# The adjacency cast to bf16 by GpSimd's transfers and turned into masks by VectorE in place, in a two-layer graph attention kernel

**Profiler page.** One profiled execution on the slowest core, in us unless ns is written; L12 is line 12 of the kernel. 1 busy time (PEld: TensorE's weight loads), 2 busy tenths in 40 slices (PEclk: granted clock), 3 DMA queues, 4 the chain that ended last, 5 costly groups with the idle time before them and its releaser, 6 DMA issues.

```text
span 873.3 us, 26949 instructions
## 1 busy us (share of the span) xinstructions
PE 746.5 (85%) x11504; PEld 371.9 (43%) x11504; DVE 679.1 (78%) x1092; ACT 662.8 (76%) x798; POOL 115.8 (13%) x93
## 2 busy tenths in 40 slices
PE   6377978879988899789988899889998899988982
PEld 4122333335633365234543356233653346434862
DVE  3367877797768987799769997689877987789484
ACT  4499998887778976898678986789778986897120
POOL 4000100030002120022001120120200220121040
PEclk9599999998999999999999999999999999999997
DMA  5556124521235132332335024341324322101001
GB/s 163 121 168 145 32 102 134 127 32 50 90 118 112 30 101 92 124 74 62 110 104 131 14 86 133 99 99 39 110 78 138 56 70 78 50 2 51 2 12 40
DMA packets 41983, 73.75 MB, mean 84 GB/s; under 512 B 3073, under 2 KB 20226, under 8 KB 41858
## 3 DMA queue, kind: packets, MB, share of 16 engines
q1 hardware_dynamic: 41858, 71.97, 30.1%
HBM read 55.05 MB, written 16.91 MB: 82 GB/s over the span
## 4 chain that ended last, share of the span: by engine, by line
PE 52%; ACT 22%; issue 14%; DVE 10%; ACTq 1%; POOL 0%; DVEq 0%; POOLq 0%
ACT weights L664 16%; PE acc L495 13%; PE slot L541 11%; PE slot L453 9%; DVE weights L877 5%; PE slot L465 4%; PE slot L552 3%; DVE atts L921 2%; PE slot L590 2%; PE slot L612 2%; PE slot L566 2%; ACT atts L699 1%; ACT hst L742 1%; ACT mask L672 1%; PE slot L596 1%
## 5 line engine op out<-in xcount | busy, mean ns | idle before, releaser
L664 ACT ACTIVATE weights<-slot 128x1024 f32<-128x1024 f32 x504 | 484.1, 1039 | 80.0 <-PE slot L453 55.8
L877 DVE SCALAR_TENSOR_TENSOR weights<-mask,weights 128x1024 f32<-128x1024 bf16 x336 | 405.9, 1246 | 67.4 <-ACT weights L664 61.4
L495 PE MATMUL acc<-weights,vst 64*17 64x512 f32 x4096 | 290.4, 603 | 1.6 <-ACT weights L664 1.1
L453 PE MATMUL slot<-qst,kst 49*32 49x512 f16 x4096 | 221.9, 393 | 79.4 <-DVE atts L921 24.5
L453 PEld LDWEIGHTS slot<-qst,kst 49*32 49x32 f16 x4096 | 65.3, 91 | 245.9 <-ACT weights L664 91.5
L541 PEld LDWEIGHTS slot<-hst,atts 128*128 128x128 f32 x896 | 104.3, 191 | 35.5 <-issue 20.9
L465 PE MATMUL slot<-mask,same 64*32 64x512 bf16 x1344 | 116.1, 392 | 0.6 <-ACT mask L672 0.6
L541 PE MATMUL slot<-hst,atts 128*128 128x129 f32 x896 | 113.8, 280 | 3.0 <-DVE turn L934 2.9
L814 POOL TENSOR_TENSOR rstd<-vareps,exponent 128x4 f32<-128x4 f32 (+1 forms) x24 | 38.7, 1614 | 467.2 <-DVE vareps L948 467.2
L894 DVE SCALAR_TENSOR_TENSOR atts<-turn,hst,mask 128x1024 f32<-128x1024 f32 x64 | 82.5, 1313 | 2.5 <-ACT turn L751 2.2
L495 PEld LDWEIGHTS acc<-weights,vst 64*17 64x17 f32 x4096 | 66.7, 94 | 25.8 <-PE acc L495 4.8
(11 more groups left out here) (126 smaller groups left out, 582.6 us busy)
## 6 DMA issues: line engine op xcount, KB each, us to landing
raw<-in_adjT SPq DMA_DIRECT2D x64, 512.0 KB, 3.6
q_scratch<-atts SPq DMA_DIRECT2D x24, 256.0 KB
k_scratch<-atts SPq DMA_DIRECT2D x24, 256.0 KB
qst<-q_scratch SPq DMA_DIRECT2D x16, 384.0 KB
kst<-k_scratch SPq DMA_DIRECT2D x16, 384.0 KB
xT_sb<-in_xT SPq DMA_DIRECT2D x8, 512.0 KB, 4.6
x_sb<-in_x SPq DMA_DIRECT2D x8, 512.0 KB, 4.3
out<-x SPq DMA_DIRECT2D x16, 256.0 KB, 2.7
```

The lines of the kernel that those rows point to most:

```text
L453: mm = pe.matmul(ps[VW * i:VW * (i + 1), j * HALF:(j + 1) * HALF], kst[b % 2][rows, p, keys], qst[b % 2][rows, p, cols], start=True, stop= ...
L495: mm = pe.matmul(acc[VW * i:VW * i + HD + 1, g * HALF:(g + 1) * HALF], vst[b % 2][rows, t, g * HG + i], weights_of(b, 4 * n + 2 * g + i // ...
L664: act.activation(to, ps[:], ACT.Exp, scale=SCALE / GROWN ** 2).then_inc(exp_done, 1)
L877: dve.scalar_tensor_tensor(out=to.rearrange("p (j n) -> p j n", j=2), in0=masks[b % 2][:, t, c * HALF:(c + 1) * HALF].unsqueeze(1).to_broa ...
```

**Starting point.**

| what | before |
|---|---|
| time, median of 3 | 874.34 us (871.84 to 875.12) |
| profiled execution, its time and its span | 875.27 us, 873.3 us |
| TensorE busy | 746.5 us, 85% |
| VectorE busy | 679.1 us, 78% |
| ScalarE busy | 662.8 us, 76% |
| GpSimd busy | 115.8 us, 13% |
| mean granted TensorE clock | 0.967 |
| HBM read, written | 55.05 MB, 16.91 MB |
| chain that ended last, by engine | PE 52%, ACT 22%, issue 14%, DVE 10% |
| ScalarE's mask passes in that chain | 1% |

**Computes.**

```python
# x: 8 x 1024 x 128 float32, adj: 8 x 1024 x 1024 int32 of 0 and 1
# layer 0: attention of 8 heads of 16 over the neighbours
scores = einsum("bhqd,bhkd->bhqk", q, k) / sqrt(16)
w = softmax(where(adj[:, None] > 0, scores, -1e9), axis=-1)
x = layernorm(x + (w @ v) @ Wo + bo)
# layer 1: additive attention
h = x @ W.T
e = (h @ a1)[:, :, None] + (h @ a2)[:, None, :]
e = where(e >= 0, e, 0.2 * e)
att = softmax(where(adj > 0, e, -9e15), axis=2)
x = layernorm(x + att @ h)
```

**Change tried.** The int32 adjacency went in 64 transfers of 512 KB from the SP queue into two buffers `raw`, and ScalarE made a mask tile from each. Now GpSimd issues four transfers of 1 MB for each batch, which cast int32 to bf16 on the way and land in the mask's own place, and VectorE makes a mask piece of two tiles in place, in one pass. The masks of the units and of TensorE's additions are waited for by piece. The two `raw` buffers and `cutoff` are gone. The first four transfers are issued at the start, before most of GpSimd's own setup.

```diff
 SP_AT:   all "raw" jobs dropped
 ACT_AT:  all "mask" jobs dropped (they were at 2, 8, 12, 15, 17, 19, 24 and, for the next batch, 63)
 POOL_AT = {
-    6: [("pow1", -1)], 17: [("pow3", -2)], 22: [("pow2", -2), ("hsum", -1)], 51: [("residual", 0)],
+    6: [("pow1", -1)], 17: [("pow3", -2)], 22: [("pow2", -2), ("hsum", -1)], 47: [("adj0", 1)], 48: [("adj1", 1)], 50: [("residual", 0)], 57: [("adj2", 1)], 59: [("adj3", 1)],
 }
 DVE_AT = {
+    0: [("mask2", 0)], 2: [("mask3", 0)],
...
-    46: [("atts4", -1)], 54: [("atts5", -1)], 56: [("atts6", -1), ("norm2", -2)], 58: [("atts7", -1)],
-    59: [("norm3", -2)], 62: [("out0", -1)],
+    46: [("atts4", -1)], 54: [("atts5", -1)], 56: [("atts6", -1), ("norm2", -2), ("mask0", 1)], 58: [("atts7", -1)],
+    59: [("norm3", -2)], 61: [("mask1", 1)], 62: [("out0", -1)],
 }
...
-    RAW = 2
+    PIECES = 4
+    PT = T // PIECES
...
-                    pe.wait_ge(masks_made, b * T + t + 1)
+                    pe.wait_ge(masks_made, b * PIECES + t // PT + 1)
...
-            def make_mask(b, t):        # ScalarE
-                if b > 1:
-                    act.wait_ge(atts_made, (b - 1) * T)
-                m = t % RAW
-                act.wait_ge(raw_in[m], (b * (T // RAW) + t // RAW + 1) * 16)
-                act.activation(masks[b % 2][:, t], raw[m][:], ACT.Relu, bias=cutoff[:], scale=-BIG).then_inc(masks_made, 1)
...
+            def load_adjacency(b, i):   # GpSimd
+                if b > 1:
+                    pool.wait_ge(atts_made, (b - 2) * T + PT * (i + 1))
+                pool.dma_start(masks[b % 2][:, PT * i:PT * (i + 1)],
+                               adjT[b, PT * i * 128:PT * (i + 1) * 128].rearrange("(t p) n -> p t n", p=128)
+                               ).then_inc(adj_in[i], 16)
+
             pool.memset(ones[:], 1.0)
+            for i in range(PIECES):
+                load_adjacency(0, i)
...
-                dve.wait_ge(masks_made, b * T + t + 1)
+                dve.wait_ge(masks_made, b * PIECES + t // PT + 1)
...
+            def make_mask(b, i):        # VectorE
+                dve.wait_ge(adj_in[i], (b + 1) * 16)
+                at = masks[b % 2][:, PT * i:PT * (i + 1)]
+                dve.tensor_scalar(at, at, 0.0, BIG, ALU.is_le, ALU.mult).then_inc(masks_made, 1)
```

More of the change, by code:

```diff
@@ L33 @@
 SP_AT = {
[L34 to L37, removed]
+    2: [("xT", 1)],
+    26: [("partsq", 1)],
+    30: [("partsk", 1), ("shift", 1)], 35: [("stackq", 1)], 37: [("stackk", 1)],
+    38: [("stackr", 1)], 40: [("store0", -2)], 42: [("x", 0)],
     55: [("store1", -2)],
@@ L46 @@
 ACT_AT = {
[2 rows of a table removed]
+    4: [("acc2", -1), ("acc3", -1)], 14: [("ctxT", -1)],
+    19: [("q", 1)], 22: [("k", 1)],
     26: [("x1T", -1)], 30: [("cc", 1)], 32: [("h0", -1)], 35: [("fi", -1)], 36: [("acc0", 0), ("acc1", 0)], 39: [("h1", -1)],
[1 row of a table removed]
+    62: [("v0", 1)], 63: [("v1", 1)],
 }
 POOL_AT = {
-    6: [("pow1", -1)], 17: [("pow3", -2)], 22: [("pow2", -2), ("hsum", -1)], 51: [("residual", 0)],
+    6: [("pow1", -1)], 17: [("pow3", -2)], 22: [("pow2", -2), ("hsum", -1)], 47: [("adj0", 1)], 48: [("adj1", 1)], 50: [("residual", 0)], 57: [("adj2", 1)], 59: [("adj3", 1)],
 }
 DVE_AT = {
[1 row of a table removed]
[1 row of a table added]
     12: [("out1", -2)], 14: [("out2", -2)], 16: [("wo", -1), ("out5", -2), ("stats1", -1)], 17: [("aggr1", -1)],
@@ L175, in build_fast @@
         half = sb("half", [128, 1], F32)
-        cutoff = sb("cutoff", [128, 1], F32)
         usq = sb("usq", [D, 2], F32)
@@ L186, in build_fast @@
         xT_sb = sb("xT_sb", [D, N], F32)
-        raw = [sb(f"raw{i}", [128, N], I32) for i in range(RAW)]
         masks = [sb(f"mask{i}", [128, T, N], BF16) for i in range(2)]
@@ L267, in build_fast @@
         xb_made = sem("xb_made")
-        raw_in = [sem(f"raw{i}_in") for i in range(RAW)]
+        adj_in = [sem(f"adj{i}_in") for i in range(PIECES)]
         masks_made = sem("masks_made")
@@ L340, in load_x @@
                 sp.dma_start(x_sb[:], x[b].rearrange("(t p) d -> p t d", p=128)).then_inc(x_in, 16)
[L342 to L346, removed]
             def send_parts(b, s):
@@ L391, in job @@
             def job(name, me):
-                if name[:3] == "raw":
-                    load_raw(me, int(name[3]))
-                elif name[:5] == "stack":
+                if name[:5] == "stack":
                     load_stack(me, name[5])
@@ L418, in _ @@
                     sp.dma_start(dst[:], src).then_inc(consts_in, 16)
-            for t in range(RAW):
-                load_raw(0, t)
             sp.dma_start(bo_all[:], bo_row.to_broadcast([128, D])).then_inc(bo_in, 16)
@@ L425, in _ @@
                     for name, me in jobs_at(SP_AT, b, pos, B):
-                        if not (b == -1 and name in ("xT", "raw0", "raw1")):
+                        if not (b == -1 and name == "xT"):
                             job(name, me)
@@ L685, in job @@
                     read_acc(me, int(name[3]))
-                    return
-                if name[:4] == "mask":
-                    make_mask(me, int(name[4]))
                     return
@@ L799, in _ @@
             pool.memset(half[:], 0.5)
-            pool.memset(cutoff[:], BIG / 2.0)
             pool.memset(exponent[:], -0.5).then_inc(pool_step, 1)
@@ L838, in job @@
                     split_sum(me)
+                elif name[:3] == "adj":
+                    load_adjacency(me, int(name[3]))
                 elif name[:3] == "pow":
@@ L851, in _ @@
                     for name, me in jobs_at(POOL_AT, b, pos, B):
-                        job(name, me)
+                        if not (b == -1 and name[:3] == "adj"):
+                            job(name, me)
         @block.vector
@@ L903, in keep_mask @@
                 link(dve.tensor_scalar(at, at, 0.0, None, ALU.is_equal))
[L905 to L911, removed]
+            def make_mask(b, i):
+                dve.wait_ge(adj_in[i], (b + 1) * 16)
+                at = masks[b % 2][:, PT * i:PT * (i + 1)]
+                dve.tensor_scalar(at, at, 0.0, BIG, ALU.is_le, ALU.mult).then_inc(masks_made, 1)
             def split(b, s):
```

**Effect.** New time over old: 1.0293, so slower.

The change makes the kernel slower. It takes 898.71 us (median of 4, 893.13 to 905.01) against 873.16 us in the same comparison (871.84 to 875.12); the ratio is 1.0293, 95% interval 1.0221 to 1.0365. The profiled execution of it was the longest of the four, 905.01 us (span 902.9), so its trace shows a few microseconds more than the median does.

What follows compares the result with a forecast made beforehand. TensorE was taken to bound a batch's first half, VectorE its end. Steady batches -7, VectorE +5, batch 0 -5, start +2, and 1 us for GpSimd's issues and less jostling gave about -6: 868 us, 856 to 881 in 8 of 10.

Steps and rivals of the forecast that it cites:

- its last term: Across the kernel: GpSimd's issues land with time to spare and there is less jostling, a gain of 1 us.
- the slow case: At VectorE's third and fourth mask piece: slow casting transfers make it wait about 1.5 us a batch; about 882 us.
- The start: Before the first unit: 4 MB of adjacency asked for at once, not 1 MB, delays it by perhaps 2 us.
- VectorE's passes: 32 added mask passes, 0.64 us each; two per batch fall where VectorE idles little, costing 5 us in all.
- The strongest way to the other side: Slow casting transfers: VectorE waits about 1.5 us a batch, start loses 6 us; about 882 us (slower by over 0.5%: 0.22).
- ScalarE's relief: In steady batches, removing ScalarE's mask passes, mostly off the path, gains 1 us a batch, 7 us in all.
- The gain forecast for batch 0: In batch 0, where ScalarE is fully busy, about seven passes (8 us) leave it; counted as 5 us gained.

**Why the prediction was wrong.**

I forecast 868 us and a gain; the kernel takes 898.7 us.

**The main cause is the order of GpSimd's queue.** GpSimd issued the third and fourth piece of a batch's adjacency behind its addition of x and the bias. That addition waits for x, and x waits in the sync queue behind a store that VectorE releases late in the batch. The pieces then landed after VectorE, which works in order, had reached their mask pass: it waited 19.8 us in five batches, and TensorE stood at its lower clock level (1.2 GHz) for 41 us of the five steady batches instead of 10. With the two pieces issued ahead of that addition, and VectorE, ScalarE and TensorE unchanged in their order, the kernel went from 898.7 to 883.1 us, from 1.0293 to 1.0091 of the kernel before, and a steady batch from 107.96 to 102.49 us (before: 101.06), with the waits gone and 10 us at the lower clock again. The step of the prediction that failed is its last term, GpSimd's issues "that land with time to spare", for which it even took a microsecond off. It had priced the slow case at a wait of about 1.5 us a batch and ascribed it to slow casting. The transfers were not slow (5.6 us from issue to landing, the third one 8.4 us as it went out together with the fourth); they were issued about 10 us late, and a steady batch paid 5.5 us. The trace of before held what was needed: in steady batches the load of x was issued only after the store that follows VectorE's normalisation, and GpSimd's addition had waited 20.6 to 21.5 us for x before it ran. I read the table's positions as times and did not follow what GpSimd waits for at the position ahead of the new issues.

**The start was under-sized, 2 us for 6.7, and by the trace for a missing term.** The first unit started at 39.45 instead of 32.76 us, with the DMA engines 0.83 to 0.94 busy in every 10 us of the first 40. The prediction charged the delay to four pieces of 1 MB asked for at once while the stacks (the operands of the scores) are fetched. But these four had landed by 16.6 us, before the first stack was asked for at 21.84. In flight beside the stacks were the next batch's first two pieces, which GpSimd issued at 23.63 us, ahead of the stack of k (26.56), and which the prediction did not count. With VectorE's passes doubled, GpSimd issued those two at 26.65 us, behind the stack of k (25.94), and the first unit started at 35.06 us, though the four first pieces went out as early as before. So the order of these two issues is worth about 4 us by these traces, one of each kernel, and the rest, 2.3 us, meets the forecast in size only: it comes with a later beginning (the first matmul for q at 8.75 instead of 5.27 us). No run moved the two pieces alone. A run that issued the four pieces after GpSimd's own setup and held the next two back left the first unit at 40.04 us: the parts of q and k left 3.9 us sooner, but then shared the DMA engines with the four pieces. The strongest way to the other side had 6 us for the start, which is about what came, though it tied them to slow casting.

**ScalarE's relief was over-sized in steady batches, 1 us each for about nothing.** In the kernel before, cutting ScalarE's passes of batches 2 to 7 to one column, 39 us of its busy time, left the time at 872.8 against 873.4 us (ratio 0.9993, 0.9974 to 1.0011) and a steady batch at 101.07 against 101.06 us. TensorE sets the pace there: where six of a batch's eight passes lie it was busy 37.26 of 38.09 us, and 37.25 of 38.09 us without them. The gain forecast for batch 0, 5 us, has a counterpart: the stretches from the first unit to the first and to the second batch's residual addition became 4.3 and 5.8 us shorter. Part of the 5.8 us is clock: this stretch had a granted clock of 0.95 before and 1.00 after. No run isolates whether ScalarE's relief did the rest; with the two pieces ahead the first of these stretches was back at 104.52 us, and with the start moved as well it was 100.32 us again.

**VectorE's passes were about right as a term.** The pass took 0.685 us where 0.64 was estimated. 5 us had been counted for all of them; cutting them to one column gave 3.7 us (883.1 to 879.4 us, both with the pieces ahead; the intervals of their ratios overlap). But the room was then used up: doubling the passes cost 25.8 us for 22 us of work, and TensorE's time at the lower clock in the steady batches rose from 10 to 34 us.

**What stays open:** with the pieces ahead, a steady batch is still 1.42 us longer than before, 7 us in all. The traces say where: from the issue of the load of x to the next batch's residual addition it takes 40.03 us at full clock, against 38.09 us before, while the rest of the batch takes 62.08 us in both. VectorE's four mask passes of a batch lie in that part, but with the passes cut to a column it still took 39.6 to 39.8 us in four of five batches (38.36 in the other). One VectorE instruction in every steady batch was stretched there while GpSimd's addition ran (2.49 to 2.93 us for 1.22, with whole passes and the pieces ahead), in the kernel before in three of five (pairs of 3.96 us for 2.36). By itself that is not enough as a cause: in the kernel before two of the three batches with such an instruction took 100.2 us, the shortest of the five. What these 2 us are was not tested.

**What to carry to other kernels.**

When an engine's queue issues transfers, they are as late as the slowest wait ahead of them in that queue. So before a transfer is put behind other work, follow that work's own wait to its end, here GpSimd, x, the sync queue, a store, VectorE, and put the issues whose data are wanted soonest first.

Taking work from an engine is worth only what its stage gives: 39 us less of ScalarE moved nothing, while a queue that is 16% busy cost two thirds of a loss of 25 us. And one price measured at the margin does not hold both ways: the first 22 us of VectorE's passes gave back about 3.7 us when nearly all of their work was left out, the next 22 us cost 25.8. Where an engine is late, look at the granted clock too: here TensorE's time at 1.2 GHz in five batches went from 10 to 41 us along with VectorE's waits.

**What the runs showed of the hardware.**

VectorE and GpSimd hold each other up. While GpSimd's addition over 128 x 1024 float32 runs, one instruction of VectorE takes much longer: a mask multiplication 2.93 instead of 1.22 us (with the third and fourth piece ahead of the addition; it starts at 416.15, the addition runs from 412.89 to 418.00), and in the kernel with doubled passes one mask pass of 0.694 us in every steady batch took 2.73 to 2.75 us:

```profile
L902 DVE TENSOR_SCALAR mask<-mask x32: 693/694/2746, 23.2 to 751.0; 128x2048 bf16<-128x2048 bf16 x32
```

With the passes cut to two elements it is 2.34 us instead of 0.165 us: the loss does not shrink with the instruction. The addition itself takes between 2.4 and 6.9 us. The times fit two holds in a row: with 2.4 us as the addition's own time, the one from 412.89 to 418.00 us was held for about 2.7 us, while VectorE's instructions beside it kept their usual length, and then ran while VectorE's instruction at 416.15 waited for it. This agrees with the Trainium skill, "SBUF — State Buffer", section "Who interferes with whom", by which the two engines share a pair of ports as an exclusive lock, and whichever issues second is held until the other is done. The kernel before has it too, so it is not what the change brought. But it made the late issues later: in the changed kernel GpSimd's addition stands ahead of them, and where it took 2.40 us VectorE waited 2.73 us for the third piece, where it took 6.2 to 6.5 us VectorE waited 4.08 to 4.55 us.

TensorE came back late to its full clock. After 13.8 us without a matmul, the kernel before had a granted clock of 0.50 (1.2 GHz, the lower of its two levels) from 30 to 40 us and 0.96 from 40 to 60 us; after 16.8 us without one, the kernel after was at 0.50 until 50 us and had 0.72 from 40 to 60 us.
